# A cast of the rotated projection placed behind the second key tile's exponentials

## What was changed

ScalarE's cast of `rotated` leaves the hook that stands between the exponentials of the first and of the second key tile, and goes into a new hook behind those of the second. The waits ahead of the cast move with it. In steps 0 and 1 there are no exponentials, and the order is as it was.

```diff
@@ attention, ScalarE's slot
                     prepare["scalar"](act, step, i, j, HU * step + h, part_bank)
                 if on(step - 2):
                     exps(step - 2, h, j, tile_halves[1])
+                if preparing(step) and "scalar_late" in prepare:
+                    prepare["scalar_late"](act, step, i, j)
                 aside("scalar_slot")(act, step, i, j)
@@ rope_attention
                 nc.scalar.activation(flat[k][:, 0:width(i)], bank[:, 0:width(i)], ACT.Identity,
                                      bias=bias_qk[:, u % 2 * 4 + i:u % 2 * 4 + i + 1]).then_inc(core.part_free, 1)
-            else:
+
+        def scalar_late(act, u, i, order):
+            tile, k = 4 * u + i, i % 2
+            if order == 1:
                 if u >= 1:
                     act.wait_ge(stored, 128 * (u - 1) + 64 * (i // 2 + 1))
                 act.wait_ge(rotated_done, tile + 1)
                 nc.scalar.copy(part[0][:, i * S:i * S + width(i)], rotated[k][:, 0:width(i)]).then_inc(hi_done, 1)
@@ rope_attention, the hooks handed to attention
-                       vector_late=vector_late, gpsimd=gpsimd, sync=sync),
+                       scalar_late=scalar_late, vector_late=vector_late, gpsimd=gpsimd, sync=sync),
```

## The computation

```python
q = _apply_rope(proj(Wq, bq), sin, cos)
k = _apply_rope(proj(Wk, bk), sin, cos)
v = proj(Wv, bv)
scores = jnp.einsum('bhqd,bhkd->bhqk', q, k) * scale
cam = (pos < start_budget) | (pos >= s - recent_budget)    # 52 + 128 keys are kept
scores = jnp.where(cam[None, None, None, :], scores, neg)
attn = jax.nn.softmax(scores, axis=-1)
out = jnp.einsum('bhqk,bhkd->bhqd', attn, v)
```

## The kernel as it stood

| what | value |
|---|---|
| time, median of 3 runs (lowest to highest) | 2927.84 us (2920.91 to 2944.01) |
| profiled execution: time, span | 2921.26 us, 2919.5 us |
| busy in the span: TensorE, VectorE, ScalarE, GpSimd | 78%, 54%, 33%, 18% |
| casts of `rotated` (L1773): number, median, first and last start | 32, 480 ns, 1204.5 us to 1541.4 us |
| 1400 to 1450 us: TensorE, VectorE, ScalarE, GpSimd busy | 30.12, 32.37, 24.20, 22.39 us of 50 |
| granted TensorE clock, 1400 to 1450 us | 0.67 of full speed |

### One profiled run, no edit

The page is one execution under the profiler, slowest core; times in us unless marked ns, Lnnn a source line. Parts: engine busy times, 40 slices in busy tenths (PEclk is TensorE's granted clock), DMA queues, the critical chain, the costliest instruction groups (busy, mean ns, idle before and its releaser), DMA issues. The chain is left out here.

```text
span 2919.5 us, 44461 instructions
## 1 busy us (share of the span) xinstructions
PE 2273.0 (78%) x15813; PEld 1195.7 (41%) x15813; DVE 1583.5 (54%) x2873; ACT 955.2 (33%) x1810; POOL 531.2 (18%) x439
## 2 busy tenths in 40 slices
PE   4788887499508982766667586999999999999994
PEld 2455554055304441333334364444444444444442
DVE  4566665588657766456656255344354444444423
ACT  2355556166425552143446124111111111111110
POOL 2011442311103000132334131000011000010002
PEclk8899987599759995777676798999999999999997
DMA  4332340532042002111111400210101010100001
GB/s 97 113 99 70 92 131 31 137 66 45 1 180 108 0 1 75 37 43 32 52 38 39 177 2 1 87 43 1 43 0 43 0 43 0 43 0 0 0 0 58
DMA packets 113950, 147.96 MB, mean 51 GB/s; under 512 B 28176, under 2 KB 79504, under 8 KB 112272
## 3 DMA queue, kind: packets, MB, share of 16 engines
q1 hardware_dynamic: 101520, 125.08, 14.0%
q10 hardware_dynamic: 9216, 12.59, 1.5%
q0 software_dynamic: 3072, 8.41, 0.8%
HBM read 110.66 MB, written 35.05 MB: 50 GB/s over the span
## 5 line engine op out<-in xcount | busy, mean ns | idle before, releaser
L1033 PE MATMUL bank<-xt_hi,w 128*128 x2048 | 632.9, 386 | 43.1 <-POOL w L2383 37.8
L2309 DVE SCALAR_TENSOR_TENSOR inner<-bank,gelu 128x512 f32<-128x512 f32 x128 | 88.5, 692 | 595.8 <-PE bank L1033 595.8
L1033 PE MATMUL bank<-xt_lo,w 128*128 x1024 | 395.4, 386 | 0.0
L2246 PE MATMUL bank<-w,inner_part 128*128 128x512 f16 x1536 | 342.0, 379 | 0.0
L872 ACT ACTIVATE p_exp<-bank 128x512 f32<-128x512 f32 (+4 forms) x512 | 271.2, 530 | 201.7 <-PE bank L772 99.8
L1033 PEld LDWEIGHTS bank<-xt_hi,w 128*128 128x128 f16 x2048 | 203.5, 99 | 296.4 <-issue 62.9
L930 DVE TENSOR_REDUCE top<-bank 128x1 f32<-128x512 f32 (+5 forms) x512 | 263.0, 544 | 101.9 <-PE bank L807 94.2
L2276 ACT ACTIVATE gelu<-bank 128x512 f32<-128x512 f32 x128 | 76.4, 597 | 693.2 <-PE bank L1033 693.0
L997 POOL TENSOR_TENSOR p_lo<-p_exp,p_hi 128x512 f16<-128x512 f32 (+1 forms) x160 | 190.5, 1191 | 577.3 <-ACT p_hi L872 505.8
L872 ACT ACTIVATE p_hi<-bank 128x512 f16<-128x512 f32 (+4 forms) x512 | 273.4, 534 | 0.0
L2383 POOL TENSOR_TENSOR w<-code,s_lo 128x768 f16 x56 | 100.4, 1815 | 845.1 <-DVE w L2353 845.1
(11 more groups left out here) (238 smaller groups left out, 4053.8 us busy)
## 6 DMA issues: line engine op xcount, KB each, us to landing
q_stack<-qk_parts_hi SPq DMA_DIRECT2D x64, 128.0 KB, 2.3
qk_parts_hi<-qk_part SPq DMA_DIRECT2D x48, 128.0 KB, 1.9
qk_parts_lo<-qk_part SPq DMA_DIRECT2D x48, 128.0 KB, 1.8
raw<-in_x_t SPq DMA_DIRECT2D x16, 256.0 KB, 4.1
k_stack<-qk_parts_hi SPq DMA_DIRECT2D x32, 128.0 KB, 3.0
q_stack<-qk_parts_lo SPq DMA_DIRECT2D x32, 128.0 KB, 2.8
x<-in_x SPq DMA_DIRECT2D x4, 1024.0 KB, 7.7
raw<-in_ctx ACTq DMA_DIRECT2D x16, 256.0 KB, 2.9
```

What stands on the lines that cost most here:

```text
L1033: last = nc.tensor.matmul(out, lhs(a, c), rhs(b, c), start=(c == 0 and n == 0), stop=(c == chunks - 1 and n == 2 and not more))
L2246: last = nc.tensor.matmul(core.psum[4 + t][:], part[p][n][:, t * P:(t + 1) * P], w[j][n % 2][q][:, (4 + n // 2) * GROUP:(5 + n // 2) * GROUP],
L2309: nc.vector.scalar_tensor_tensor(inner[n % 2][:], core.psum[2 * (n % 2) + 1][:], H_SCALE / W_SCALE, gelu[n % 2][:], ALU.mult, ALU.mult).th ...
```

## A guess before measuring

VectorE was taken to set the pace in 24 odd slots of the rope attention; removing its stops, 12 x 1.33 + 12 x 1.05 = 28.6 us, of which about 27 us kept, gave 2900 us, range 2888 to 2915 us.

## Measured

| | before | after |
|---|---|---|
| median of 7 runs (lowest to highest) | 2933.71 us (2920.91 to 2944.01) | 2907.86 us (2900.08 to 2913.37) |
| profiled execution's span | 2919.5 us | 2903.5 us |
| steps 2 to 7 of the rope attention, by the traces | 288.93 us | 260.23 us |

A forecast was written before the change was run, and what follows sets the result against it.

The forecast's parts named there:

- the wait that it named: Rope attention, odd slots, steps 2 to 7: VectorE stops ahead of p_lo for ScalarE's second-tile exponentials, behind the cast; 28.6 us.
- VectorE sets the pace there: Rope attention, 24 odd slots of steps 2 to 7: VectorE works back to back between its waits, stopping once per slot.
- The exponentials fit into ScalarE's idle time, and the cast starts no later: ScalarE, odd slots: exponentials move ahead into idle time; the cast still starts when the sum is done, delaying no subtraction or stores.
- In the 180-column slots the gain reaches TensorE: 180-column slots, end of the half: TensorE's next maxima scores wait for VectorE's negated rows, so they gain too; stop 1.05 us.
- A likelier disappointment: Rope attention, odd slots: half of the gain turns into waits for TensorE's product, 2913 us; no separate chance given.
- About 27 us is kept: After 512-column slots: the following p_lo may stop a little at ScalarE, so about 27 us of 28.6 us is kept.
- Slower, if the second tile's scores came late: 24 slots: scores later than the rotated sum would delay the cast some 1.1 us each, 2954 us; called unlikely.
- 2900 us, and almost even chances of over and under one per cent: Whole kernel: 2900 us; chance 0.45 of faster by over 1%, 0.52 of within 1%, 0.03 of slower by over 1%.

## Afterwards

### Why the prediction was right

The main cause is the wait that it named. Before, ScalarE's second-tile exponentials stood behind a cast that waited for VectorE's rotated sum, and VectorE, two instructions after that sum, waited for those exponentials: an engine waiting for the consequence of its own work, 28.6 us in 24 slots of the stretch in which projections, maxima and attention overlap. After the change this wait is 0.7 us, all idle time ahead of `p_lo` is down from 40.9 to 14.4 us, and the stretch is 28.70 us shorter (288.93 to 260.23 us). With the cast left in its old place but freed of its wait, the stretch was 26.80 us shorter, with no stop left in those 24 slots, and the kernel took 2909.5 us against 2925.31 us; so the wait was the cost, and the order only a way to be rid of it.

- *VectorE sets the pace there, and the stop is 1.33 us in the 512-column slots and 1.05 us in the 180-column ones, twelve of each, 28.6 us.* Right. With the change made in the 512-column slots alone the stretch lost 16.84 us (12 x 1.33 = 16.0), in the 180-column slots alone 11.92 us (12 x 1.05 = 12.6). The second is the cleaner figure: there the wait for `p_exp` fell by 12.7 us and VectorE's busy time stayed at 178.0 us. That the first is so near 16.0 is in part luck: the wait for `p_exp` fell by 12.9 us alone, the multiplications took 6.3 us less, and the wait for TensorE's scores grew by 6.3 us. That the stop could be read as time rested on VectorE's rows having no idle time between one stop and the next wait for TensorE.
- *The exponentials fit into ScalarE's idle time, and the cast starts no later.* Right: in the 512-column slots the cast starts 0.77 us after the start of the sum, as before (1.05 us in one of the twelve), and all the exponentials end before the sum starts.
- *In the 180-column slots the gain reaches TensorE, whose scores for the row maxima wait for the negated maxima that VectorE writes.* Right: TensorE's wait for them fell from 17.8 to 6.3 us in the stretch, and to 6.2 us with the change in the 180-column slots alone, but not with it in the 512-column slots alone (18.5 us).
- *A likelier disappointment: half of the gain turns into waits for TensorE's product, 2913 us.* It came in part: VectorE's wait for the scores behind the next projection grew by 5.0 us, not by some 14. In one pair of slots the projection of 512 columns took 4.97 us, not 4.13: the granted clock was 0.52 in it, nearly all at the lower level of 1.2 GHz, where it had been 0.62, though TensorE had stood idle 0.32 us before its maxima scores, not 1.42 us. Over the whole stretch the clock rose, from 0.72 to 0.76. Why the clock came up later in that pair wasn't tried.
- *About 27 us is kept, as p_lo of the slot after a 512-column sum may stop at ScalarE a little.* The stop came, in the even slots: 2.2 us more of waiting for `p_hi` and 0.7 us for `p_exp`. The sum missed two terms: the 5.0 us of TensorE above, and 6.3 us by which the multiplication by the sine became shorter. That they nearly cancel is luck, and so is the closeness of 28.70 to 28.6 us. With GpSimd's subtraction beside it cut from 512 to 8 columns, in the old order, the multiplications took 11.8 us instead of 24.4, with the stops unchanged at 28.6 us and the stretch 8.60 us shorter: a side gain, but no rival to the stop.
- *Slower, if the second tile's scores came late.* They didn't: after the change the exponentials end before the sum starts in all 24 slots. The margin is 1.17 to 2.46 us in the 512-column slots, but as little as 0.07 us in the 180-column ones.
- *2900 us, and almost even chances of over and under one per cent.* The 27 us were taken from the median of three runs, 2927.84 us; the median of seven is 2933.71 us, and 27 us less is 2906.7 us, beside the 2907.86 us measured. That closeness is in part luck too: the same kernel's median was 2925.31 us on another occasion. The ratio of 0.992 lies within one per cent. Its interval, 18 to 29 us, holds the 28.70 us of the stretch just at its end; whether the other stages give a few microseconds back on average isn't settled. In the profiled execution they did, by 12.7 us, but 9.2 us of that was in the first layer's feed-forward part, where single VectorE instructions took 1.87 and 4.36 us instead of 0.23 and 0.49 us.

The page of the Trainium skill called Perfetto Trace Analysis says, in its section Optimization Strategy, to look for the gaps on the limiting engine and for the semaphore that each of them waits on. Here the releaser had to be followed one step further: the gap of 1.33 us ended when ScalarE was done, at 1402.09 us, and ScalarE's cast had itself been released by VectorE 1.7 us earlier, at 1400.40 us; the trace of before shows both.

### What to carry to other kernels

When the busiest engine stops for another engine at the same place in every slot, look at what the other one was doing just before: if it was itself released by the busy engine, something that needs no such release stands behind something that does, and the order of that queue is worth the whole stop. Read the stop from the rows of the slot, multiply by the slots, and expect the sum to hold where the busy engine has no other idle time until the next real limit; here 28.6 us of stops became a stretch 28.70 us shorter, with 5.0 us more of waiting for TensorE and 6.3 us of shorter multiplications beside it. A change of one order also moves who runs beside whom, which can lengthen or shorten instructions that nobody touched.

### What the runs showed of the hardware that was not expected

VectorE's instructions with two inputs can take longer when GpSimd works beside them: the 180-column multiplication took 0.35 us or 1.31 us. Of before, GpSimd's timeline around one multiplication of 180 columns:

```profile
1383.71 1.15 POOL L997 TENSOR_TENSOR p_lo<-p_exp,p_hi 90x512 f16<-90x512 f32 x1 [0.82 <-ACT p_hi L872]
```

and VectorE's:

```profile
1383.37 0.35 DVE L1794 STREAM_SHUFFLE swapped<-flat 128x180 f32<-128x180 f32 x1
1383.76 1.31 DVE L1796 TENSOR_TENSOR by_sin<-swapped,sin 128x180 f32<-128x180 f32 x1
```

After the change the multiplication of the same pair runs before GpSimd gets there:

```profile
1377.91 0.35 DVE L1801 TENSOR_TENSOR by_sin<-swapped,sin 128x180 f32<-128x180 f32 x1
...
1377.98 1.29 POOL L999 TENSOR_TENSOR p_lo<-p_exp,p_hi 90x512 f16<-90x512 f32 x1 [0.93 <-ACT p_hi L872]
```

Started 0.05 us after GpSimd's subtraction, the multiplication took 1.31 us and ended 0.21 us after it; started 0.07 us ahead of it, it took 0.35 us, and the subtraction became 0.14 us longer (1.29 us for 1.15). With GpSimd's subtraction cut to 8 columns all twelve took 347 ns on average. The same happened to `p_lo` when the cast was freed of its wait: it came to lie behind GpSimd's other subtraction and took 1.51 us in the 512-column slots (0.78 us before), which gave back some of what the removed stop had brought. In these rows the one that started first kept its own length and the other became longer; that the other stood still meanwhile fits them, but they don't show it directly. The page of the Trainium skill called SBUF — State Buffer says in Who interferes with whom that a VectorE instruction with two SBUF inputs contends with a GpSimd instruction that reads SBUF, and that the order of issue decides who blocks; these rows agree, with the numbers above.
